# An RWKV mixer with a 16-way mixture of experts on eight cores: mixing products on VectorE, second norm's scaling on ScalarE, five experts cast ahead of time, loads spread out

### What is the reference?

```python
# B, T, C = 8, 2048, 1024; per core one sequence
h  = layernorm(x)
xx = shift(h, 1)                                  # the token before
xk, xv, xr = (h * m + xx * (1 - m) for m in (time_mix_k, time_mix_v, time_mix_r))
k, v, r = xk @ Wk.T, xv @ Wv.T, xr @ Wr.T
x1 = x + (sigmoid(r) * wkv(k, v)) @ Wo.T          # wkv: a scan over the tokens
f  = layernorm(x1)
gate = causal_conv(f, conv_w, width 3)            # 1024 -> 512
shared = silu(gate) * (f @ shared_up) @ shared_down
probs = softmax(f @ router_w); two best of 16, weights normalised
routed = sum over the chosen e < 15: w_e * (silu(f @ gate_e) * (f @ up_e)) @ down_e
         + w_15 * f                               # the sixteenth expert is the identity
out = x1 + shared + routed
```

### What was edited?

- The products of the token differences with the three mixing vectors leave ScalarE (`mixes`) for VectorE (`mixmul`). The first block's k mix becomes a product and a sum in place of one fused operation.
- The second norm's subtract-and-scale leaves VectorE (`ln2norm`) for ScalarE (in `ln2`).
- The weights of experts 3, 5, 7, 9 and 11 are cast from float32 to bfloat16 into a DRAM tensor during the mixer, in 30 halves, each behind a k or r product of units 7 to 21; in the expert stage SyncE loads them without a cast (`pre_w`).
- The mixer's weights of units 3 to 7 are each asked for behind k of three units before; the output weights behind k5. The convolution's weights come in four quarters, behind r23, r25, r27 and r29. The first experts' weights are asked for between the base additions in place of eight in a row.
- Rows are gathered two experts ahead, into eight buffers in place of four.
- At the start, the statistics and the norms no longer wait for the parameters.

```diff
+PRE = [3, 5, 7, 9, 11]
...
+    ewb_d = dram("ewb_d", [len(PRE), 3, 128, 4096], BF16, "Internal")
...
-    xrow = [place(f"xrow{j}", [128, C], BF16, o_y + 8192 + 2048 * j)[0] for j in range(4)]
+    xrow = [place(f"xrow{j}", [128, C], BF16, (o_y + 8192 if j < 4 else o_lt - 8192) + 2048 * j)[0] for j in range(8)]
...
+            def mixmul(s, b):
+
+                v.wait_ge(s_dv, DV.v if b == 2 else MS(f"v:diff{s}"))
+                for cc in range(CC):
+                    DV(v.tensor_scalar(mix[s % 2][:, b, cc, :], mix[s % 2][:, 2, cc, :], TM(b, cc), None, OP.mult))
+                DV.ms[f"v:mx{s}_{b}"] = DV.v
+
             def mixadd(s, b):
-                v.wait_ge(s_sc, MS(f"s:mx{s}_{b}"))
+                v.wait_ge(s_dv, MS(f"v:mx{s}_{b}"))
                 DV(v.tensor_tensor(mix[s % 2][:, b], mix[s % 2][:, b], prev, OP.add), f"x{'kvr'[b]}{s}")
...
-            v.wait_ge(s_par, 16)
             for g in range(4):
                 first_stats(g)
+            v.wait_ge(s_par, 16)
             first_mix()
...
-                    if s >= 1 and d >= 4:
-                        ln2norm(4 * (s - 1) + d - 4)
                     if s < S_LAST:
                         if d == 3:
                             diff(s + 1)
                         if d >= 5:
                             mixadd(s + 1, d - 5)
+                        if 4 <= d <= 6:
+                            mixmul(s + 1, d - 4)
...
-                centred(x1r[g % 2][:], st2[g % 2], ln2tok[g % 4][:])
-                SC.ms[f"s:rs2_{g}"] = SC.v
+                scr = st2[g % 2]
+                centred(x1r[g % 2][:], scr, ln2tok[g % 4][:])
+                s_.wait_ge(s_sc, SC.v)
+                SC(s_.activation(scr[:, 5:6], scr[:, 1:2], AF.Copy, scale=scr[:, 4:5]))
+                s_.wait_ge(s_sc, SC.v)
+                SC(s_.activation(ln2tok[g % 4][:], x1r[g % 2][:], AF.Identity, scale=scr[:, 4:5], bias=scr[:, 5:6]), f"ln2n{g}")
...
-                    if s < S_LAST and d >= 4:
-                        mixes(s + 1, 6 * (d - 4), 6 * (d - 3))
...
             def expert_w(m):
 
+                if m // 3 in PRE:
+                    return
...
+            def precast(u):
+
+                i, j, h = u // 6, u // 2 % 3, slice(2048 * (u % 2), 2048 * (u % 2 + 1))
+                g_.dma_start(ewb_d[i, j, :, h], ew_d[j, PRE[i], :, h]).then_inc(s_pre[i], 16)
...
-            for d in range(CC):
+            def unit_weights(d):
                 g_.dma_start(wqkv[:, d].rearrange("p b k o -> p (b k o)"), wq_d[d]).then_inc(s_w[d], 16)
+
+            for d in range(3):
+                unit_weights(d)
...
+            for d in range(3, CC):
+                g_.wait_ge(s_pe, MS(f"t:k{d - 3}"))
+                unit_weights(d)
+            g_.wait_ge(s_pe, MS("t:k5"))
             g_.dma_start(wo[:].rearrange("p k o -> p (k o)"), wo_d[:]).then_inc(s_wo, 16)
+            for n in range(7, 7 + 3 * len(PRE)):
+                g_.wait_ge(s_pe, MS(f"t:k{n}"))
+                precast(2 * (n - 7))
+                g_.wait_ge(s_pe, MS(f"t:r{n}"))
+                precast(2 * (n - 7) + 1)
...
-            g_.wait_ge(s_pe, MS("t:r23"))
-            g_.dma_start(cwS[:].rearrange("p k o -> p (k o)"), cw_d[:]).then_inc(s_cw, 16)
+            for i in range(4):
+                g_.wait_ge(s_pe, MS(f"t:r{23 + 2 * i}"))
+                g_.dma_start(cwS[:, 6 * i:6 * (i + 1)].rearrange("p k o -> p (k o)"), cw_d[:, 3072 * i:3072 * (i + 1)]
+                             ).then_inc(s_cw, 16)
...
-            for m in range(3):
-                expert_w(m)
+            expert_w(0)
             scatter(0, slice(0, 12))
-            for m in range(3, 5):
-                expert_w(m)
-            expert_w(6)
-            expert_w(7)
-            for g in range(2):
-                add_base(g)
+            g_.wait_ge(s_pe, MS("t:wo15"))
+            expert_w(1)
+            add_base(0)
+            expert_w(2)
+            add_base(1)
+            expert_w(3)
             scatter(1, slice(12, 16))
...
             for g in range(4, 12):
                 add_base(g)
+                if g in (4, 6, 8):
+                    expert_w((5, 6, 7)[g // 2 - 2])
             identity_rows()
-            for g in range(12, 16):
+            for g in range(12, 15):
                 add_base(g)
+            rows(1)
+            add_base(15)
             expert_w(8)
             for e in range(NE):
-                if e + 1 < NE:
-                    rows(e + 1)
+                if e + 2 < NE:
+                    rows(e + 2)
...
+            def pre_w(m):
+
+                i = PRE.index(m // 3)
+                sy.wait_ge(s_pre[i], 16 * 6)
+                sy.wait_ge(s_pe, w_free(m))
+                sy.dma_start(wsl[m % 9][:], ewb_d[i, m % 3]).then_inc(s_pw[m % 9], 16)
...
+            for e in PRE:
+                for j in range(3):
+                    pre_w(3 * e + j)
```

More of the change, by code:

```diff
@@ L194, in build_one @@
         s_z, s_zr, s_scat, s_ti = sem("s_z"), sem("s_zr"), sem("s_scat"), sem("s_ti")
-        s_xrow = [sem(f"s_xrow{i}") for i in range(4)]
+        s_pre = [sem(f"s_pre{i}") for i in range(len(PRE))]
+        s_xrow = [sem(f"s_xrow{i}") for i in range(8)]
         s_idr = [sem(f"s_idr{i}") for i in range(TT)]
@@ L198, in build_one @@
         s_ew = [sem(f"s_ew{i}") for i in range(9)]
+        s_pw = [sem(f"s_pw{i}") for i in range(9)]
         s_ls = [sem(f"s_ls{i}") for i in range(2)]
@@ L289, in unit @@
                         if n == 0 and b == 0:
-                            t.wait_ge(s_dv, MS(f"v:xk0_{kc}"))
+                            t.wait_ge(s_dv, MS(f"v:xk0_{kc // 4}"))
                         mm = t.matmul(ps[:, 2 * b + n % 2, :], unit_w(d, b, kc),
@@ L334, in turn2 @@
                 c, i = g // 4, g % 4
-                t.wait_ge(s_dv, MS(f"v:ln2n{g}"))
+                t.wait_ge(s_sc, MS(f"s:ln2n{g}"))
                 if g in (10, 11):
@@ L393, in rows_in @@
                     n = column(e, j)
-                    t.wait_ge(s_xrow[n % 4], 16 * (n // 4 + 1))
+                    t.wait_ge(s_xrow[n % 8], 16 * (n // 8 + 1))
                     if n <= 1:
@@ L401, in rows_in @@
                     for kc in range(CC):
-                        mm = t.transpose(xgps(n)[:, kc, 0:w], xrow[n % 4][0:w, 128 * kc:128 * (kc + 1)], IDM[0:w, 0:w])
+                        mm = t.transpose(xgps(n)[:, kc, 0:w], xrow[n % 8][0:w, 128 * kc:128 * (kc + 1)], IDM[0:w, 0:w])
                     PE(mm, f"xt{n}")
             def weights(m):
-                t.wait_ge(s_ew[m % 9], 16 * (m // 9 + 1))
+                early = m // 3 in PRE
+                count = sum((k // 3 in PRE) == early for k in range(m % 9, m + 1, 9))
+                t.wait_ge((s_pw if early else s_ew)[m % 9], 16 * count)
             def gate_up(b, ic):
@@ L422, in gate_up @@
                         if q == 0:
-                            t.wait_ge(s_cw, 16)
+                            t.wait_ge(s_cw, 16 * 4)
                         t.wait_ge(s_dv, MS(f"v:halo_s{q}"))
@@ L555, in first_mix @@
                     hs = slice(4 * h, 4 * h + 4)
-                    DV(v.tensor_tensor(mix[0][:, 2, hs], cur[:, hs], prev[:, hs], OP.subtract), f"diff0_{h}")
+                    DV(v.tensor_tensor(mix[0][:, 2, hs], cur[:, hs], prev[:, hs], OP.subtract))
                     v.wait_ge(s_dv, DV.v)
                     for cc in range(4 * h, 4 * h + 4):
-                        DV(v.scalar_tensor_tensor(mix[0][:, 0, cc, :], mix[0][:, 2, cc, :], TM(0, cc), prev[:, cc, :],
-                                                  OP.mult, OP.add), f"xk0_{cc}")
+                        DV(v.tensor_scalar(mix[0][:, 0, cc, :], mix[0][:, 2, cc, :], TM(0, cc), None, OP.mult))
+                    v.wait_ge(s_dv, DV.v)
+                    DV(v.tensor_tensor(mix[0][:, 0, hs], mix[0][:, 0, hs], prev[:, hs], OP.add), f"xk0_{h}")
             def diff(s):
@@ L612, in x1add @@
                 if g >= 2:
-                    v.wait_ge(s_sc, MS(f"s:rs2_{g - 2}"))
+                    v.wait_ge(s_sc, MS(f"s:ln2n{g - 2}"))
                 DV(v.scalar_tensor_tensor(x1r[g % 2][:], ps[:, 6:8, :].rearrange("p a b -> p (a b)"), 1.0,
                                           x1r[g % 2][:], OP.mult, OP.add, accum_out=st2[g % 2][:, 0:1]), f"x1_{g}")
[L617 to L620, removed]
             def lgev(c):
@@ L748, in _ @@
             DV(v.memset(car[:], 0.0))
-            v.wait_ge(s_par, 16)
             for g in range(4):
                 first_stats(g)
+            v.wait_ge(s_par, 16)
             first_mix()
+            DV.ms["v:diff0"] = DV.v
+            mixmul(0, 1)
             mixadd(0, 1)
+            mixmul(0, 2)
             mixadd(0, 2)
@@ L781, in _ @@
             x1add(13)
-            ln2norm(12)
             route(0, early)
@@ L785, in _ @@
             x1add(14)
-            ln2norm(13)
             hmul(("S", 0), 3)
             x1add(15)
-            ln2norm(14)
-            ln2norm(15)
             halo_s(1)
@@ L886, in out2 @@
```

(43 more changed lines are left out.)

### What does the profiler show before the change?

The page is one execution under the profiler, slowest core; times in us unless marked ns, Lnnn a source line. Parts: engine busy times, 40 slices in busy tenths (PEclk is TensorE's granted clock), DMA queues, the critical chain, the costliest instruction groups (busy, mean ns, idle before and its releaser), DMA issues.

```text
span 1028.2 us, 11569 instructions; the slowest of 8 cores (1003.7 to 1028.2 us)
## 1 busy us (share of the span) xinstructions
PE 694.8 (68%) x3732; PEld 348.7 (34%) x3732; DVE 391.6 (38%) x663; ACT 350.4 (34%) x616; POOL 203.5 (20%) x212
## 2 busy tenths in 40 slices
PE   1456679867867995439699774677656566765692
PEld 1122233333423442215244242344333333443350
DVE  3537967767875835113321211221111112121120
ACT  4449886875762344113000011212111111211120
POOL 3000000000000000720420223533232233332231
PEclk9987988988989897759899977888778788887897
DMA  7991022340359398179274669999999999999953
GB/s 147 187 197 63 0 83 55 120 123 32 118 118 194 125 172 228 52 124 205 53 160 56 110 117 172 158 179 176 179 184 178 179 164 164 174 175 178 206 97 64
DMA packets 35540, 140.38 MB, mean 137 GB/s; under 512 B 5264, under 2 KB 9488, under 8 KB 28688
## 3 DMA queue, kind: packets, MB, share of 16 engines
q0 software_dynamic: 21376, 101.79, 58.5%
q1 hardware_dynamic: 14096, 37.77, 11.6%
HBM read 153.54 MB, written 47.01 MB: 195 GB/s over the span
## 4 chain that ended last, share of the span: by engine, by line
PE 35%; DMA 33%; ACT 11%; issue 9%; DVE 6%; another core or an unknown queue 3%; POOL 1%; ACTq 0%; SPq 0%; DVEq 0%; POOLq 0%
DMA xrow<-ln_d,ti 24%; PE ps L427 8%; PE ps L446 7%; PE ps L291 6%; DMA x1r<-x 5%; PE ps L369 4%; PE ps L481 3%; PE ps L466 2%; PE ps L434 2%; ACT mix L894 2%; PE ps L402 2%; DMA xr<-x 2%; DMA out<-ysb,ti 1%; ACT ln1tok L843 1%
## 5 line engine op out<-in xcount | busy, mean ns | idle before, releaser
L291 PE MATMUL ps<-mix,wqkv 128*128 128x512 bf16 x768 | 191.6, 406 | 42.5 <-DVE mix L570 21.9
L446 PE MATMUL ps<-xgT,wsl 128*128 128x320 bf16 x960 | 155.9, 328 | 1.1 <-ACT xgT L925 1.1
L402 PE MATMUL ps<-tri_sb,xrow 128*128 128x128 bf16 (+1 forms) x360 | 35.4, 274 | 137.0 <-DMA xrow<-ln_d,ti 124.1
L291 PEld LDWEIGHTS ps<-mix,wqkv 128*128 128x128 bf16 x768 | 77.4, 103 | 145.1 <-issue 70.7
L446 PEld LDWEIGHTS ps<-xgT,wsl 128*128 128x128 bf16 x960 | 99.9, 107 | 54.6 <-issue 6.9
L427 PE MATMUL ps<-lnS,cwS 128*128 128x512 bf16 x384 | 91.2, 396 | 40.0 <-DVE lnS L736 40.0
L936 ACT ACTIVATE sg<-ps 128x320 f32<-128x320 f32 (+1 forms) x76 | 35.8, 471 | 193.5 <-PE ps L446 106.7
L1077 POOL DMA_INDIRECT out<-ysb,ti x48 | 74.1, 1544 | 89.7 <-DVE ysb L727 55.2
L466 PE MATMUL ps<-wsl,hE 128*128 128x512 bf16 (+1 forms) x360 | 88.1, 378 | 2.2 <-DVE hE L718 0.8
L369 PE MATMUL ps<-wo_sb,yT 128*128 128x512 bf16 x256 | 64.6, 411 | 23.2 <-DVE lg L624 12.1
L402 PEld LDWEIGHTS ps<-tri_sb,xrow 128*128 128x128 bf16 (+1 forms) x360 | 29.3, 129 | 145.9 <-issue 145.7
(11 more groups left out here) (127 smaller groups left out, 820.0 us busy)
## 6 DMA issues: line engine op xcount, KB each, us to landing
wsl<-ew POOLq DMA_DIRECT2D x45, 1024.0 KB, 19.8
x1r<-x SPq DMA_DIRECT2D x18, 512.0 KB, 5.2
out<-x1r SPq DMA_DIRECT2D x16, 512.0 KB, 5.5
out<-fx POOLq DMA_DIRECT2D x16, 512.0 KB, 7.3
xr<-x SPq DMA_DIRECT2D x14, 512.0 KB, 3.8
wqkv<-wq POOLq DMA_DIRECT2D x8, 768.0 KB, 28.7
ln_d<-ln2tok SPq DMA_DIRECT2D x16, 256.0 KB, 2.5
l2t_d<-ln2T SPq DMA_DIRECT2D x4, 1024.0 KB, 12.2
```

The costliest lines, as they stand in the source:

```text
L291: mm = t.matmul(ps[:, 2 * b + n % 2, :], unit_w(d, b, kc), mix[s % 2][:, b, kc, :], start=(kc == 0), stop=(kc == CC - 1))
L402: mm = t.transpose(xgps(n)[:, kc, 0:w], xrow[n % 4][0:w, 128 * kc:128 * (kc + 1)], IDM[0:w, 0:w])
L446: mm = t.matmul(ps[:, bank, 0:CAP], slot_view(m)[:, kc, osl], xgT[q % 3][:, kc, :], start=(kc == 0), stop=(kc == CC - 1))
```

### What were the times without the change?

| | before |
|---|---|
| median of 3 runs | 1030.61 us (1023.45 to 1034.21) |
| profiled execution | 1029.6 us, span of its slowest core 1028.2 us |
| spans of the cores | 1003.7 to 1028.2 us |
| granted TensorE clock, mean by core | 0.848 to 0.861 |
| busy share: PE, VectorE (DVE), ScalarE (ACT), GpSimd (POOL) | 68%, 38%, 34%, 20% |
| chain of waits by engine: PE, DMA, ACT, issue, DVE | 35%, 33%, 11%, 9%, 6% |

### What was predicted before the run?

It took the expert stage as bound by transfers and the mixer by short dependences broken by loads behind casting-queue bursts. Sum: 1030 - 40 (casts) - 40 (bursts) - 12 (mixer) + 7 (casts moved forward) = 945 us, range 900 to 995.

### What happened to the run time?

Run time went down by 6.2%.

The changed kernel takes 966.5 us (median of 4 runs, 959.1 to 972.5) against 1030.2 us (median of 4); the ratio is 0.9385, with a 95% interval of 0.9302 to 0.9467. That is 64 us less, where 85 were forecast. The profiled execution took 965.7 us, its slowest core (core 0) 963.8.

The account below looks back on a forecast made before the run.

Parts of the forecast that it names:

- Fifteen weights that no longer cast in the expert stage: Expert stage: fifteen weights of 1.05 MB no longer cast on the casting queue give back about 43 us, counted as 40.
- Rows asked two ahead: Expert stage: rows asked two ahead add no bandwidth, only let the stage use what it has; no gain of their own.
- Bursts of weight loads: Start and chain of waits: x, x1 and unnamed-queue waits of 97 us become about 45 once spread; 40 us counted.
- Products on VectorE: Mixer: TensorE's waits for the mixing sum shorten by some 3 us each, with earlier statistics about 12 us in all.
- The casts moved forward: Mixer: 93 us of DMA time fits where the share is 0.27, lifts it to near 0.85, costs 7 us.
- the strongest way to a slower kernel: Blocks 1 and 2: casts delay x and x1 loads, expert stage gains nothing, bursts merely move; near 1060 us; slower 0.06.

### Why was the prediction right in its direction and 21 us too hopeful?

The largest single effect is the cast taken out of the expert stage, which goes at the pace of its transfers. With nothing cast ahead, and all else of the change kept, that stage took 428.5 us, with five experts cast ahead 381.7: 46.8 us. But the same casts, made in the mixer, filled the transfer engines there and cost 37 us, not the 7 that were forecast; this is the main cause of the shortfall. With the casts cut to 1/32 of their bytes, the same requests and pacing kept, the mixer took 307.1 us in place of 344.4 and the kernel 937.4.

So casting five experts ahead is worth some 10 us on the whole (46.8 - 37.3), and 3 us by the four cores that had nearly equal clocks in both runs. The main cause of the 64 us, net, is the weight loads spread out: with the bursts back the kernel took 996.1 us, 30 us more. The rows asked earlier (14 us), the moved engine work (13) and the earlier start (4) make up most of what is left. Each of these numbers but the last is the changed kernel with one part taken back.

Step by step, as the prediction put them:

- *Fifteen weights that no longer cast in the expert stage give back 43 us, of which 40 were counted.* Right: 46.8 us, or 3.0 us per MB of the 15.7 MB, where 5.9 - 3.2 = 2.7 had been taken from the two queues' totals before.
- *Rows asked two ahead add no bandwidth and gain nothing by themselves.* Too small by 14 us: with rows asked one ahead the kernel took 982.3 us and the expert stage 395.4 us in place of 381.7. But the 118 us that TensorE waited for rows before (core 1) were no measure of the gain. With rows two ahead the wait for rows is 11 us and the wait for the evictions of the rows 91 (10 before), behind outputs on the same engines that wait for the additions into DRAM. Of 118 us most moved, and the stage gained 14.
- *Bursts of weight loads hold up the x1 loads, an x load at the start and an unnamed queue; spread out, 97 us of waits become 45, of which 40 are gained.* Right for the x1 loads, 31 us in size: with the bursts back the mixer was 15.9 us longer and the shared stage 14.9, and the kernel took 996.1 us. The two x1 waits of 25 to 29 and 21 to 26 us, on all eight cores before, are after the change 20 us on two cores and 7 to 18 us on five. The wait in 405 to 465 us did not shrink as forecast: 26 us on core 7 before, 32 after, and 4 to 37 us on seven of the eight cores.
- *Products on VectorE shorten TensorE's waits for the mixing sum by some 3 us each, with the earlier start 12 us in all.* Near in size, half right in mechanism. With the engines' work put back the mixer was 13.2 us longer and the kernel took 977.0 us; since its first unit product then started 1.5 us earlier, the moves are worth 11.7 us, and the first unit product of the changed kernel starts 3.7 us earlier than before. But the waits for the mixing sum fell by only 7 us over four (20.7 to 13.7, core 1), and the wait for the first k mix rose by 2.6. Where the rest comes from was not separated, so that the size came out near is in part luck.
- *The casts moved forward fit into the mixer, at a share near 0.85, and cost 7 us.* This is the term that failed, 37 us in place of 7, twice mis-sized. First, a cast from DRAM to DRAM took more than the 5.9 us per MB taken from the queue's mean: 13.50 MB took 67.0% of 170 us, 8.4 us per MB, so the share went to 0.94. (Part of that is the crowding itself: with two experts cast, at a share of 0.58, it was 7.8, and the plain queue's transfers went from 3.1 us per MB at 0.30 to 4.3 at 0.94.) Second, the price is not in proportion to the share. With two experts cast, one piece a unit, the share was 0.58 and the mixer 310.4 us, 3 us over nearly empty casts. At 0.94 a store of x1 took 13.4 us in place of 4.1 and the load behind it 24.6 in place of 6.1. They follow each other on one of only two buffers, so VectorE waited 33 us for such loads in place of 4 on core 1, whose mixer was 36 us longer. TensorE's granted clock in that stretch was 0.85 in place of 0.89 to 0.90, but on core 1 it was busy 206 ns a product in both cases, and on two other cores 3 to 4% longer at 0.82 to 0.83: an estimate of 4 us at most.

Added up by these runs: casts out of the expert stage -46.8, rows -13.7, bursts -30.8, engines -13.2, start -3.7, casts in the mixer +37.3, in all -70.9 us, against -67.1 by the medians of the cores' spans and -63.7 by the times. The parts act on each other, so the sum need not close.

The forecast named as the strongest way to a slower kernel that the casts hold up the x loads in 15 units by two to three us each. That happened, 37 us in all over the mixer. The kernel got faster even so because the other conditions of that way did not hold: the expert stage gained, and the bursts did not merely move.

The Trainium skill, "DMA: Bandwidth & Descriptors", section "Issuing engines are not separate DMA queues", says that transfers asked for by different engines run on the same 16 DMA engines and interleave. The trace agrees: the plain queue's x1 loads, asked for by SyncE, took 24.6 us beside the full pieces of the casting queue, asked for by GpSimd, and 6.1 us beside nearly empty ones.

### What carries over to other kernels?

Work moved into an idle stretch is nearly free only while the stretch keeps slack: here 3 us at a share of 0.58 and 37 us at 0.94. Size it by the moved transfer's own cost there, not by its queue's mean, and look at which load-store loop of that stretch has only two buffers. Two experts spread thinly (958.2 us) did at least as well as five paced densely (966.5 us). A wait for one transfer, in a stage whose transfer engines are full, can move to another place when it is removed: here 118 us of waits for rows were worth 14 us. Count the bytes first, the waits second. And read a wait on all cores before calling it gone: the chain of one core showed 4 us where most others still showed 13 to 37.

### What did the runs show of the hardware that was not expected?

Casting 512 KB pieces from DRAM to DRAM took 8.4 us of the 16 engines' time per MB written when the engines were full (13.50 MB in 67.0% of 170 us) and 7.8 us at a share of 0.58 (6.21 MB in 28.6%), where the mean of the casting queue before, a mix of casting loads, gathers and additions, was 5.9. The landing of a 512 KB x1 load on the plain queue rose with the share: 6.1 us at 0.30, 8.7 at 0.58, 24.6 at 0.94.
